# Graph attention stage of a GNN and mixture-of-experts kernel: row sums from two more columns of the weighting products, three banks of 342 columns, ELU and output base on ScalarE

## The chip, the cores and the metric

The kernel runs on one core of a Trainium2 chip. The metric is device microseconds of one execution. The kernel before took a median of 1848.27 us in three runs (1846.42 to 1851.27). Its profiled execution took 1849.12 us.

## The reference

1250 nodes of 1024 features pass through a two-layer graph network, a feed-forward block, a graph attention layer and a mixture of eight experts. Only the attention layer and what reads its output matter here:

```python
h = x @ W
al = h @ a_l; ar = h @ a_r
e = jnp.exp(-jax.nn.leaky_relu(al[src] + ar[dst], negative_slope=0.1))
rowsum = jax.ops.segment_sum(e, src, num_segments=N)
h_prime = jax.ops.segment_sum(e[:, None] * h[dst], src, num_segments=N)
x = x + jax.nn.elu(h_prime / (rowsum[:, None] + 1e-5))
...
x = layernorm(x)            # then x + x_normalised is the base of the output
normed = x * rsqrt(mean(x ** 2) + 1e-6) * norm_weight
logits = normed @ router_weight.T
```

`e` has one value for every edge; the kernel holds it as a dense matrix of 1250 x 1250, the edge function of two node scores times the count of edges between the two nodes. All products are float32, carried by pairs of a high part (float32r) and a rest.

## The kernel before

The program is a row of stages with a barrier between them: counting edges and the first projection, the dense stages, the attention stage, routing, and the experts. `attention_phase` is the attention stage. It goes over ten tiles of 125 nodes; every engine has its own program, written by hand as a `step(t, u, q)` for tile t, and `tiles` runs three steps unrolled, four in a loop and three unrolled. Nothing reorders the instructions: each engine takes them as written, and semaphores tie the engines together. u is t modulo 2, the buffer of a pair.

Edge weights are made two tiles ahead. GpSimd adds the two scores (`edge_z`, L1519), VectorE makes the leaky step (`edge_leaky`, L1609), ScalarE the exponential (`edge_exp`, L1551), VectorE multiplies with the counts (`edge_weight`, L1616), ScalarE copies the high part (`edge_high`, L1556), and VectorE subtracts it for the rest and adds up the rows (`edge_low`, L1620 and L1622). TensorE multiplies the weights with `gh` and `gl`, the high part and rest of h, in two halves of 512 columns, 30 products each (`half`, L1695 to L1697). Between the halves it sums the rows by one small product (L1703) and transposes the token of tile t-3 (`turn`, L1709); behind them it multiplies that token with the router (`route`, L1716).

After both halves ScalarE evicts them, scaled by the reciprocal of the row sum (L1577). VectorE takes the minimum (L1645), ScalarE the exponential of it (L1581), and VectorE adds twice (L1649, L1652), takes the statistics (L1655, L1659), and normalises (L1666) with a standard deviation that GpSimd made (L1525, L1527). ScalarE squares and accumulates the normalised row (L1588), GpSimd makes the second root (L1532, L1534) and the base of the output (L1536). VectorE makes the token one step later (L1630). SP loads counts and x and stores token and base, in an order written out as well.

## Time and profile before

| what | value |
|---|---|
| median of three runs | 1848.27 us |
| profiled execution | 1849.12 us |
| its span, first to last instruction | 1847.4 us |
| mean granted TensorE clock | 0.939 |
| attention stage, GpSimd's first to the routing stage's first load | 1162.7 to 1396.3 us |
| TensorE's first and last 512-wide product in it | 1182.0 and 1358.0 us |

The span is what the trace covers; the difference to the execution's time lies around it. A granted clock of 1 is 2.4 GHz, 0.5 is 1.2 GHz. In the rows, PE is TensorE, DVE VectorE, ACT ScalarE, POOL GpSimd, SP the engine that issues most DMAs. A row of the timeline gives start, duration, engine, line of the program and what is written from what; matmul rows overlap, so a product's cost is the distance between two starts. Idle time in brackets stands before the instruction, with the one that ended it.

### The profile page before, as it was taken

Reading aid. Unit: us, or ns where it says so; the run is one execution under the profiler, and the core shown is the slowest. Engines: PE = TensorE matmul, PEld = TensorE weight load, DVE = VectorE, ACT = ScalarE, POOL = GpSimd, SP = SyncE. Lnnn points to the kernel's source line nnn. Section 1 sums busy time; section 2 is a strip of 40 time slices with the busy share of each in tenths; the row PEclk is TensorE's granted clock in tenths of the full one; section 3 lists DMA queues with packets and bytes.
Section 4 is the critical chain, followed back from the end, with each engine's and each line's share of the span. In section 5 each row is a group of like instructions: output and inputs, shape, how many; then the busy total and the mean of one; then the engine's idle time right before and its main releaser. Section 6 shows DMA issues by size and latency. Waiting matters only on the chain. (4 is left out here: it accounts for less than half of the span.)

```text
span 1847.4 us, 23993 instructions
## 1 busy us (share of the span) xinstructions
PE 1589.5 (86%) x7651; PEld 1297.3 (70%) x7652; DVE 756.9 (41%) x1331; ACT 407.2 (22%) x635; POOL 436.3 (24%) x486
## 2 busy tenths in 40 slices
PE   1999998799998999999699699598870699869996
PEld 0677666577786877777588588486760598858995
DVE  7765663200032130000634455588766323443311
ACT  2112211200021130001201211223321244543421
POOL 5000000011115743222322000124333133332322
PEclk9999999799999999999899899799975699889998
DMA  3332322632345453333422310212223365556434
GB/s 119 100 106 90 113 96 86 222 106 96 116 165 203 175 206 127 140 128 133 156 94 86 115 37 19 89 67 106 110 98 108 140 178 168 162 160 231 86 77 79
DMA packets 60435, 225.99 MB, mean 122 GB/s; under 512 B 17005, under 2 KB 17773, under 8 KB 59241
## 3 DMA queue, kind: packets, MB, share of 16 engines
q1 hardware_dynamic: 42400, 159.43, 24.1%
q0 software_dynamic: 9744, 34.64, 8.1%
q10 hardware_dynamic: 8246, 31.31, 5.1%
q8 instruction: 28, 0.46, 0.1%
q14 instruction: 17, 0.14, 0.0%
HBM read 148.40 MB, written 76.98 MB: 122 GB/s over the span
## 5 line engine op out<-in xcount | busy, mean ns | idle before, releaser
L761 PE MATMUL dense_own<-wh,dense_xt 128*125 128x512 f32 x480 | 193.4, 403 | 0.3 <-issue 0.3
L763 PE MATMUL dense_own<-wh,dense_xt 128*125 128x512 f32 x480 | 190.3, 396 | 0.0
L762 PE MATMUL dense_own<-wl,dense_xt 128*125 128x512 f32 x480 | 190.1, 396 | 0.0
L334 PE MATMUL dense_agg<-gh,counts 125*125 125x512 f32 x400 | 159.9, 400 | 12.3 <-DVE dense_ident L301 10.3
L296 DVE TENSOR_TENSOR dense_y<-dense_own,dense_mean 125x512 f32<-125x512 f32 x40 | 25.9, 685 | 325.1 <-PE dense_own L343 307.2
L335 PE MATMUL dense_agg<-gl,counts 125*125 125x512 f32 x400 | 158.7, 397 | 0.0
L1311 PE MATMUL neigh_counted<-graph_hot_src,graph_hot_dst 128*125 128x416 f16 (+1 forms) x612 | 122.9, 355 | 13.9 <-DVE graph_hot_src L1253 13.9
L341 PE MATMUL dense_own<-wh,dense_xt 128*125 128x512 f32 x320 | 128.9, 403 | 6.0 <-DVE wl L138 5.2
L343 PE MATMUL dense_own<-wh,dense_xt 128*125 128x512 f32 x320 | 128.2, 401 | 0.0
L342 PE MATMUL dense_own<-wl,dense_xt 128*125 128x512 f32 x320 | 127.6, 399 | 0.0
L1311 PEld LDWEIGHTS neigh_counted<-graph_hot_src,graph_hot_dst 128*125 128x125 f16 x612 | 76.2, 139 | 59.9 <-DVE graph_hot_src L1253 42.2
L1253 DVE TENSOR_SCALAR graph_hot_src<-graph_node,graph_src 128x1250 f16<-128x1250 f16 x204 | 116.9, 573 | 0.0
L763 PEld LDWEIGHTS dense_own<-wh,dense_xt 128*125 128x125 f32 x480 | 89.7, 187 | 23.2
L761 PEld LDWEIGHTS dense_own<-wh,dense_xt 128*125 128x125 f32 x480 | 89.9, 187 | 22.1 <-issue 0.7
L762 PEld LDWEIGHTS dense_own<-wl,dense_xt 128*125 128x125 f32 x480 | 89.8, 187 | 21.6
L2316 PE MATMUL experts_gate_ps<-expert_up_w,expert_xt 128*128 x200 | 70.4, 352 | 32.8 <-DVE expert_down_w L2232 16.8
L334 PEld LDWEIGHTS dense_agg<-gh,counts 125*125 125x125 f32 x400 | 74.9, 187 | 32.5 <-DVE dense_ident L301 10.5
L1695 PE MATMUL att_acc<-gh,att_ph 125*125 125x512 f32 x200 | 82.0, 410 | 14.0 <-DVE att_pl L1620 14.0
L271 ACT ACTIVATE dense_mean<-dense_agg,dense_dinv 125x512 f32<-125x512 f32 x36 | 22.8, 684 | 305.8 <-PE dense_agg L335 303.8
L335 PEld LDWEIGHTS dense_agg<-gl,counts 125*125 125x125 f32 x400 | 74.8, 187 | 19.0
L1251 DVE TENSOR_SCALAR graph_hot_dst<-graph_node,graph_dst 128x125 f16 (+1 forms) x204 | 59.5, 292 | 55.4 <-PE neigh_counted L1311 40.7
L594 ACT ACTIVATE dense_xt<-dense_agg 128x500 fp32r<-128x500 f32 x60 | 32.0, 586 | 226.6 <-PE dense_agg L752 204.1
(305 smaller groups left out, 3332.3 us busy)
## 6 DMA issues: line engine op xcount, KB each, us to landing
expert_up_raw<-in_gate_up_t SPq DMA_DIRECT2D x8, 2816.0 KB, 10.2
dense_xt<-xt SPq DMA_DIRECT2D x20, 1000.0 KB, 5.1
counts<-counts_by_src SPq DMA_DIRECT2D x20, 610.4 KB
xt<-neigh_xt SPq DMA_DIRECT2D x10, 1000.0 KB, 10.1
xt<-dense_xt SPq DMA_DIRECT2D x10, 1000.0 KB, 7.3
dense_x<-x SPq DMA_DIRECT2D x20, 500.0 KB
dense_raw<-in_w_self ACTq DMA_DIRECT2D x16, 512.0 KB
expert_down_raw<-in_down_t SPq DMA_DIRECT2D x8, 1024.0 KB, 16.3
```

Source lines behind the costliest of these rows:

```text
L334: pe.matmul(d.agg[u][j][0:P, :], d.counts[:, k, :], d.gh[0:P, k, cols], start=k == 0, stop=False)
L335: ins = pe.matmul(d.agg[u][j][0:P, :], d.counts[:, k, :], d.gl[0:P, k, cols], start=False, stop=k == T - 1)
L341: pe.matmul(d.own[u][j][0:P, :], xt[:, 0, k, :], d.wh[:, k, cols], start=k == 0, stop=False)
L342: pe.matmul(d.own[u][j][0:P, :], xt[:, 0, k, :], d.wl[:, k, cols], start=False, stop=False)
L343: return pe.matmul(d.own[u][j][0:P, :], xt[:, 1, k, :], d.wh[:, k, cols], start=False, stop=k == K - 1)
L761: pe.matmul(d.own[u][j][0:P, :], d.xt[u][:, 0, k, :], d.wh[:, k, cols], start=k == 0, stop=False)
L762: pe.matmul(d.own[u][j][0:P, :], d.xt[u][:, 0, k, :], d.wl[:, k, cols], start=False, stop=False)
L763: return pe.matmul(d.own[u][j][0:P, :], d.xt[u][:, 1, k, :], d.wh[:, k, cols], start=False, stop=k == K - 1)
L1253: dve.tensor_scalar(hot_src[h][:, :], graph.node[:, :], graph.src[:, bass.ds(c * TILES + h, 1)], None, ALU.is_equal).then_inc(hot_ready, 1)
L1311: mm = pe.matmul(counted[0:P, j, 0:n], hot_dst[h][:, :], hot_src[h][:, at:at + n], start=False, stop=False)
L1695: pe.matmul(acc[u][j][0:P, :], ph[u][:, k, :], gh[0:P, k, cols], start=k == 0, stop=False)
L2316: pe.matmul(out[:, :], xt[:, 0, k, :], high, start=k == 0, stop=False)
```

## The change

Two columns are added to `gh` (1 and -1) and to `gl` (0), so that the weighting products deliver the row sum and its negative behind the 1024 columns of h. The 1026 columns are split into three banks of 342, of which the last, with the two sums, is multiplied first. Two buffers of three banks fill six of the eight banks; the logits move into a bank of the turned token, and `turn` now waits until they are read. ScalarE evicts each bank twice with a Relu, once scaled by the reciprocal (the positive part) and once by its negative (which gives the amount below zero), and takes the exponential of minus the latter. VectorE adds that less one to x, then the positive part. The token is made from x less its mean by VectorE and scaled by ScalarE one step later; ScalarE also makes the base, as a scale and a bias on x. Mean square and base scale come from mean and variance, by ten operations on one column on GpSimd, ahead of the next `edge_z`. The token of tile t-2 is turned in step t (before: t-3), and SP stores a token in the step of its tile. The diff, cut to its core (removed lines that are printed above are mostly left out):

```diff
-G_BYTES = T * D * 4
+DG = D + 2
+G_BYTES = -(-T * DG * 4 // 32) * 32
...
+    THIRD = DG // 3
+    BANKS = [2, 0, 1]
+    width = lambda b: THIRD if b < 2 else D - 2 * THIRD
...
-        sums = ps("sums", [128, 2])
-        logit_ps = ps("logit_ps", [128, EXPERTS])
+        acc = [[ps(f"acc{u}{b}", [128, 512]) for b in range(3)] for u in range(2)]
+        turned_banks = [ps(f"turned{r}", [128, 512]) for r in range(2)]
+        turned = [bank[:, 0:4 * P].rearrange("p (k n) -> p k n", n=P) for bank in turned_banks]
+        logit_ps = turned_banks[1][0:P, 4 * P:4 * P + EXPERTS]
...
-                    store_token(t - 1, 1 - u)
+                store_token(t, u)
...
+            for c, sign in enumerate((1.0, -1.0)):
+                pool.memset(eps_two[:, c:c + 1], sign * 1e-5).then_inc(made, 1)
+                pool.memset(gh[0:P, :, D + c:D + c + 1].bitcast(F32), sign).then_inc(made, 1)
+            pool.memset(gl[0:P, :, D:DG].bitcast(F32), 0.0).then_inc(made, 1)
+            pool.wait_ge(made, 11)
...
-                pool.tensor_tensor(x[u][:, :], x[u][:, :], y[u][:, :], ALU.add).then_inc(base_ready, 1)
...
+                mean, var = moments[u][:, 0:1], moments[u][:, 1:2]
                 pool.wait_ge(moments_ready, t + 1)
...
+                if not (fixed(t) and t < 2):
+                    pool.wait_ge(token_ready, t - 1)
+                    pool.wait_ge(base_ready, t - 1)
+                then(pool.tensor_tensor(var_part[u][:, :], var, eps[:, :], ALU.add))
+                then(pool.tensor_tensor(rstd[u][:, :], var_part[u][:, :], power[:, :], ALU.pow))
+                then(pool.tensor_tensor(meansq[u][:, :], var, rstd[u][:, :], ALU.mult))
+                then(pool.tensor_tensor(meansq[u][:, :], meansq[u][:, :], rstd[u][:, :], ALU.mult))
+                then(pool.tensor_tensor(meansq[u][:, :], meansq[u][:, :], eps_rms[:, :], ALU.add))
+                then(pool.tensor_tensor(rrms[u][:, :], meansq[u][:, :], power[:, :], ALU.pow))
+                pool.tensor_tensor(both[u][:, :], rstd[u][:, :], rrms[u][:, :], ALU.mult).then_inc(both_ready, 1)
+                then(pool.tensor_tensor(base_scale[u][:, :], rstd[u][:, :], one[:, :], ALU.add))
+                then(pool.tensor_tensor(mean_part[u][:, :], mean, rstd[u][:, :], ALU.mult))
+                pool.tensor_tensor(base_bias[u][:, :], zero[:, :], mean_part[u][:, :], ALU.subtract).then_inc(bias_ready, 1)
                 if not fixed(t) or t + 3 < T:
                     edge_z(t + 3, 1 - u)
...
+            def make_token(t, u):
+                act.wait_ge(both_ready, t + 1)
+                act.wait_ge(centred_ready, t + 1)
+                act.activation(token[u][:, :], token[u][:, :], ACT.Copy, scale=both[u][:, 0:1]).then_inc(token_ready, 1)
+            def make_base(t, u):
+                act.wait_ge(bias_ready, t + 1)
+                act.activation(x[u][:, :], x[u][:, :], ACT.Identity, bias=base_bias[u][:, 0:1],
+                               scale=base_scale[u][:, 0:1]).then_inc(base_ready, 1)
+            def evict(t, u, n):
+                b = BANKS[n]
+                cols = slice(b * THIRD, b * THIRD + width(b))
+                act.wait_ge(acc_ready, 3 * t + n + 1)
+                if n == 0:
+                    act.wait_ge(rtotal_ready, t + 1)
+                    if not (fixed(t) and t == 0):
+                        act.wait_ge(elu_ready, t)
+                        act.wait_ge(x3_ready, t)
+                act.activation(h[u][:, cols], acc[u][b][0:P, 0:width(b)], ACT.Relu, scale=rtotal[u][:, 0:1])
+                act.activation(low[:, cols], acc[u][b][0:P, 0:width(b)], ACT.Relu, scale=rtotal[u][:, 1:2]).then_inc(acc_free, 1)
             def step(t, u, q):
                 ahead = not fixed(t) or t + 2 < T
                 if ahead:
                     edge_exp(t + 2)
...
+                if not (fixed(t) and t < 3):
+                    logit(t - 3)
+                evict(t, u, 0)
+                if not (fixed(t) and t < 1):
+                    make_token(t - 1, 1 - u)
+                    make_base(t - 1, 1 - u)
+                if not (fixed(t) and t < 2):
+                    turn(t - 2)
                 if ahead:
                     edge_high(t + 2, u)
...
-                    logit(t - 3)
...
-                    turn(t - 2)
...
+                evict(t, u, 1)
+                evict(t, u, 2)
+                act.wait_ge(acc_free, 3 * t + 3)
+                act.activation(low[:, :], low[:, :], ACT.Exp, scale=-1.0).then_inc(exp_ready, 1)
...
+                dve.wait_ge(pl_ready, t)
+                if not (fixed(t) and t < 2):
+                    dve.wait_ge(acc_ready, 3 * t - 3)
                 dve.scalar_tensor_tensor(weight[:, :, :], e[:, :, :], LARGEST, counts[u][:, :, :], ALU.min, ALU.mult).then_inc(weight_ready, 1)
             def edge_low(t, u):
                 dve.wait_ge(ph_ready, t + 1)
                 dve.tensor_tensor(pl[u][:, :, :], weight[:, :, :], ph[u][:, :, :].bitcast(F32), ALU.subtract).then_inc(pl_ready, 1)
-                dve.tensor_reduce(part_sum[u][:, :], weight[:, :, :].rearrange("p k s -> p s k"), AX.X, ALU.add).then_inc(part_sum_ready, 1)
...
             def step(t, u, q):
                 ahead = not fixed(t) or t + 2 < T
                 if ahead:
                     edge_leaky(t + 2, u)
...
+                dve.wait_ge(acc_ready, 3 * t + 1)
+                dve.tensor_tensor(total[u][:, :], acc[u][2][0:P, width(2):THIRD], eps_two[:, :], ALU.add).then_inc(total_ready, 1)
                 dve.wait_ge(total_ready, t + 1)
                 dve.reciprocal(rtotal[u][:, :], total[u][:, :]).then_inc(rtotal_ready, 1)
                 if ahead:
                     edge_weight(t + 2, u, q + 1)
...
                     edge_low(t + 2, u)
+                dve.wait_ge(x_loaded[u], 16 * q + 16)
                 dve.wait_ge(exp_ready, t + 1)
...
+                dve.scalar_tensor_tensor(x[u][:, :], low[:, :], -1.0, x[u][:, :], ALU.add, ALU.add).then_inc(elu_ready, 1)
                 dve.wait_ge(elu_ready, t + 1)
...
+                dve.tensor_tensor(x[u][:, :], x[u][:, :], h[u][:, :], ALU.add).then_inc(x3_ready, 1)
                 dve.wait_ge(x3_ready, t + 1)
...
                 dve.bn_aggr(moments[u][:, :], stats[u][:, :]).then_inc(moments_ready, 1)
...
+                dve.wait_ge(moments_ready, t + 1)
                 if not (fixed(t) and t < 2):
...
+                    dve.wait_ge(token_stored[u], 16 * q)
+                    dve.wait_ge(turned_ready, t - 1)
+                dve.scalar_tensor_tensor(token[u][:, :], x[u][:, :], moments[u][:, 0:1], nw_row[:, :],
+                                         ALU.subtract, ALU.mult).then_inc(centred_ready, 1)
...
+            pe.wait_ge(made, 11)
+            def third(t, u, n):
+                if n == 0:
                     pe.wait_ge(pl_ready, t + 1)
                 if not (fixed(t) and t < 2):
...
+                    pe.wait_ge(acc_free, 3 * t + n - 5)
+                b = BANKS[n]
+                cols = slice(b * THIRD, (b + 1) * THIRD)
+                out = acc[u][b][0:P, 0:THIRD]
                 for k in range(T):
...
+                    pe.matmul(out, ph[u][:, k, :], gh[0:P, k, cols], start=k == 0, stop=False)
+                    pe.matmul(out, ph[u][:, k, :], gl[0:P, k, cols], start=False, stop=False)
+                    ins = pe.matmul(out, pl[u][:, k, :], gh[0:P, k, cols], start=False, stop=k == T - 1)
                 ins.then_inc(acc_ready, 1)
...
             def turn(t, u):
                 pe.wait_ge(token_ready, t + 1)
                 pe.wait_ge(token_t_ready, t)
+                pe.wait_ge(logit_read, t)
                 for k in range(K):
                     ins = pe.transpose(turned[k // 4][:, k % 4, :], token[u][:, k * 128:(k + 1) * 128], ident[:, :])
                 ins.then_inc(turned_ready, 1)
             def route(t):
                 pe.wait_ge(token_t_ready, t + 1)
...
                 for k in range(K):
...
+                    ins = pe.matmul(logit_ps, token_t[:, k, :], router[:, k, :], start=k == 0, stop=k == K - 1)
                 ins.then_inc(logit_ready, 1)
             def step(t, u, q):
-                half(t, u, 0)
-                sum_of(t, u)
...
-                    turn(t - 3, 1 - u)
-                half(t, u, 1)
...
-                    route(t - 3)
+                third(t, u, 0)
+                if not (fixed(t) and t < 2):
+                    turn(t - 2, u)
+                third(t, u, 1)
+                third(t, u, 2)
+                if not (fixed(t) and t < 2):
+                    route(t - 2)
```

On TensorE, in step 7, this stands around the transposes. Before, with the second half behind them:

```order
L1696 MATMUL att_acc<-gl,att_ph_6406 125x512
L1697 MATMUL att_acc<-gh,att_pl_6408 125x512
L1703 MATMUL att_sums<-att_ones,att_part_sum_6426 125x2
L1709 MATMUL att_turned<-att_ident,att_token_6418 128x125 x8
L1695 MATMUL att_acc<-gh,att_ph_6406 125x512
L1696 MATMUL att_acc<-gl,att_ph_6406 125x512
```

In the change, behind the first of three thirds (att_ph and att_pl are the high part and rest of the edge weights):

```order
L1727 MATMUL att_acc<-gh,att_ph_6406 125x342
L1728 MATMUL att_acc<-gl,att_ph_6406 125x342
L1729 MATMUL att_acc<-gh,att_pl_6408 125x342
L1737 MATMUL att_turned<-att_ident,att_token_6417 128x125 x8
L1727 MATMUL att_acc<-gh,att_ph_6406 125x342
L1728 MATMUL att_acc<-gl,att_ph_6406 125x342
L1729 MATMUL att_acc<-gh,att_pl_6408 125x342
```

The transposes stand after a third of the tile's products instead of a half, two thirds are queued behind them, and the product for the row sums is gone.

On GpSimd, one step over a tile (step 0), from the statistics to the last operation of the step. Before:

```order
L1525 TENSOR_TENSOR att_rstd_6431<-att_moments_6439,att_eps 125x1
L1527 TENSOR_TENSOR att_rstd_6431<-att_rstd_6431,att_power 125x1
L1519 TENSOR_TENSOR att_z_6402<-att_al_row,scores 125x1250
L1532 TENSOR_TENSOR att_rrms_6433<-att_meansq_6435,att_eps_rms 125x1
L1534 TENSOR_TENSOR att_rrms_6433<-att_rrms_6433,att_power 125x1
L1536 TENSOR_TENSOR att_x_6410<-att_x_6410,att_y_6416 125x1024
```

In the change (att_z is the next edge sum):

```order
L1538 TENSOR_TENSOR att_var_part_6428<-att_moments_6444,att_eps 125x1
L1539 TENSOR_TENSOR att_rstd_6426<-att_var_part_6428,att_power 125x1
L1541 TENSOR_TENSOR att_meansq_6430<-att_moments_6444,att_rstd_6426 125x1
L1542 TENSOR_TENSOR att_meansq_6430<-att_meansq_6430,att_rstd_6426 125x1
L1543 TENSOR_TENSOR att_meansq_6430<-att_meansq_6430,att_eps_rms 125x1
L1544 TENSOR_TENSOR att_rrms_6432<-att_meansq_6430,att_power 125x1
L1545 TENSOR_TENSOR att_both_6434<-att_rstd_6426,att_rrms_6432 125x1
L1547 TENSOR_TENSOR att_base_scale_6436<-att_rstd_6426,att_one 125x1
L1548 TENSOR_TENSOR att_mean_part_6438<-att_moments_6444,att_rstd_6426 125x1
L1549 TENSOR_TENSOR att_base_bias_6440<-att_zero,att_mean_part_6438 125x1
L1521 TENSOR_TENSOR att_z_6402<-att_al_row,scores 125x1250
```

The edge sum moves from the third place of a step to the last, behind ten operations on one column, and the wide addition of the base is gone.

On ScalarE, step 7, from the edge exponential (att_e) on. Before:

```order
L1551 ACTIVATE att_e<-att_e 125x1250
L1577 ACTIVATE att_h_6415<-att_acc,att_rtotal_6430 125x512 x2
L1556 ACTIVATE att_ph_6406<-att_weight 125x1250
L1581 ACTIVATE att_low<-att_low 125x1024
L1567 ACTIVATE att_logit_rows<-att_logit_ps 125x8
L1562 ACTIVATE att_token_t<-att_turned 128x500 x2
L1588 ACTIVATE att_low,att_meansq_6436<-att_y_6417 125x1024
```

In the change:

```order
L1566 ACTIVATE att_e<-att_e 125x1250
L1582 ACTIVATE att_logit_rows<-att_turned 125x8
L1606 ACTIVATE att_h_6415<-att_acc,att_rtotal_6425 125x340
L1607 ACTIVATE att_low<-att_acc,att_rtotal_6425 125x340
L1588 ACTIVATE att_token_6416<-att_token_6416,att_both_6434 125x1024
L1592 ACTIVATE att_x_6410<-att_x_6410,att_base_bias_6440,att_base_scale_6436 125x1024
L1577 ACTIVATE att_token_t<-att_turned 128x500 x2
L1571 ACTIVATE att_ph_6406<-att_weight 125x1250
L1606 ACTIVATE att_h_6415<-att_acc,att_rtotal_6425 125x342
L1607 ACTIVATE att_low<-att_acc,att_rtotal_6425 125x342
L1606 ACTIVATE att_h_6415<-att_acc,att_rtotal_6425 125x342
L1607 ACTIVATE att_low<-att_acc,att_rtotal_6425 125x342
```

The copy of the logits moves from behind the ELU's exponential (att_low) to directly behind the edge exponential; the edge weights' high part (att_ph) moves behind the first eviction, token, base and the copy of the turned token, and two banks are evicted behind it.

## Rows read from the trace of the kernel before

**Rows 1.** The page: the span, and one group (mean ns behind the busy us)

```profile
span 1847.4 us, 23993 instructions
...
L334 PEld LDWEIGHTS dense_agg<-gh,counts 125*125 125x125 f32 x400 | 74.9, 187 | 32.5 <-DVE dense_ident L301 10.5
```

**Rows 2.** Four tiles: stretch, us, busy PE PEld DVE ACT POOL, PEclk, DMA, GB/s

```profile
1214.50:1296.00 81.50, 74.92 (x362) 60.79 (x361) 67.28 (x60) 27.13 (x38) 29.99 (x25) 0.98 0.27 101
```

**Rows 3.** Timeline of VectorE, four tiles (start, us, engine, line, out<-in)

```profile
1214.52 3.07 DVE L1616 SCALAR_TENSOR_TENSOR att_weight<-att_e,att_counts 125x1250 f32<-125x1250 f32 x1 [1.05 <-ACT att_e L1551]
...
1296.00 1.46 DVE L1616 SCALAR_TENSOR_TENSOR att_weight<-att_e,att_counts 125x1250 f32<-125x1250 f32 x1 [3.97 <-DMA att_counts<-counts_by_dst]
```

**Rows 4.** List of waits, attention stage (us in total, times, longest)

```profile
PE att_sums L1703 <- DVE att_total L1637: 11.7, 5, 3.3
```

**Rows 5.** Timeline of TensorE, 512-wide products, router product and transposes

```profile
1243.09 0.40 PE L1696 MATMUL att_acc<-gl,att_ph 125*125 125x512 f32 x1
...
1249.57 0.40 PE L1697 MATMUL att_acc<-gh,att_pl 125*125 125x512 f32 x1
...
1262.21 1.81 PE L1716 MATMUL att_logit_ps<-att_router,att_token_t 128*125 128x8 f32 x16
...
1272.59 1.05 PE L1709 MATMUL att_turned<-att_ident,att_token 125*128 125x125 f32 x8
```

**Rows 6.** Timeline of TensorE, 24 products of 352 columns in the expert stage

```profile
1466.02 0.33 PE L2316 MATMUL experts_up_ps<-expert_up_w,expert_xt 128*128 x1
...
1469.84 0.32 PE L2318 MATMUL experts_up_ps<-expert_up_w,expert_xt 128*128 x1
```

**Rows 7.** Groups by line, attention stage (busy us, mean ns | idle before)

```profile
L1519 POOL TENSOR_TENSOR att_z<-att_al_row,scores 125x1250 f32<-125x1250 f32 x10 | 22.8, 2288 | 7.7 <-ACT att_al_row L1546 6.3 <-DVE att_e L1609 1.4
...
L1655 DVE BATCH_NORM_STATS2 att_stats<-att_x 125x6 f32<-125x512 f32 x20 | 12.9, 685 | 0.3
...
L1556 ACT ACTIVATE att_ph<-att_weight 125x1250 fp32r<-125x1250 f32 x10 | 12.5, 1252 | 19.8 <-DVE att_weight L1616 19.8
L1577 ACT ACTIVATE att_h<-att_acc,att_rtotal 125x512 f32<-125x512 f32 x20 | 12.5, 676 | 1.4 <-PE att_acc L1697 1.4
...
L1652 DVE SCALAR_TENSOR_TENSOR att_x<-att_h,att_x 125x1024 f32<-125x1024 f32 x10 | 12.2, 1225 | 0.6
...
L1581 ACT ACTIVATE att_low<-att_low 125x1024 f32<-125x1024 f32 x10 | 10.5, 1047 | 5.3 <-DVE att_low L1645 5.3
...
L1659 DVE BATCH_NORM_AGGREGATE att_moments<-att_stats 125x2 f32<-125x12 f32 x10 | 2.0, 204 | 0.4
```

**Rows 8.** Groups by line and shape, same stretch, one narrow eviction

```profile
L1546 ACT ACTIVATE att_al_row<-att_acc 125x250 f32<-125x250 f32 x1 | 0.4, 386 | 0.0
```

**Rows 9.** Timeline of GpSimd, attention stage, and one row of VectorE

```profile
1266.13 1.22 POOL L1525 TENSOR_TENSOR att_rstd<-att_moments,att_eps 125x1 f32<-125x1 f32 x1 [10.73 <-DVE att_moments L1659]
...
1272.04 0.19 POOL L1532 TENSOR_TENSOR att_rrms<-att_meansq,att_eps_rms 125x1 f32<-125x1 f32 x1 [1.81 <-ACT att_low L1588]
1272.31 0.55 POOL L1534 TENSOR_TENSOR att_rrms<-att_rrms,att_power 125x1 f32<-125x1 f32 x1
...
1266.02 1.28 DVE L1630 SCALAR_TENSOR_TENSOR att_token<-att_y,att_rrms,att_nw_row 125x1024 f32<-125x1024 f32 x1
```

**Rows 10.** TensorE after an idle stretch, and two stretches (PEclk third from last)

```profile
1182.00 0.76 PE L1695 MATMUL att_acc<-gh,att_ph 125*125 125x512 f32 x1 [13.96 <-DVE att_pl L1620]
...
1185.02 0.39 PE L1696 MATMUL att_acc<-gl,att_ph 125*125 125x512 f32 x1
...
1182.00:1186.00 4.00, 4.00 (x12) 3.17 (x13) 3.66 (x2) 0.30 (x1) 0.00 (x0) 0.64 0.32 126
1373.00:1388.00 15.00, 10.75 (x48) 9.87 (x48) 4.79 (x3) 3.59 (x9) 4.27 (x5) 0.50 0.30 101
```

**Rows 11.** SP's queue at the stage's end

```profile
1379.57 0.26 SPq L1486 DMA_DIRECT2D out_rows<-att_x  x1
...
1394.21 0.26 SPq L1502 DMA_DIRECT2D logits<-att_logit_rows  x1
```

More of the change, by code:

```diff
@@ L1384, in attention_phase @@
         local = Map(nc, LOCAL_AT, name)
-        y = [local(f"y{u}", [P, D]) for u in range(2)]
         token = [local(f"token{u}", [P, D]) for u in range(2)]
@@ L1477, in step @@
             def step(t, u, q):
-                more = not fixed(t) or t + 2 < T
                 if not fixed(t) or t + 3 < T:
@@ L1482, in step @@
                     load_counts(t + 3, 1 - u)
-                if not (fixed(t) and t == 0):
-                    store_token(t - 1, 1 - u)
+                store_token(t, u)
                 sp.wait_ge(base_ready, t + 1)
                 sp.dma_start(node_rows(base, t), x[u][:, :]).then_inc(base_stored[u], 16)
-                if more:
+                if not fixed(t) or t + 2 < T:
                     sp.wait_ge(base_stored[u], 16 * q + 16)
@@ L1507, in _ @@
             pool.iota(square[:, :], pattern=[[1, P]], base=0, channel_multiplier=-1).then_inc(made, 1)
-            pool.memset(power[:, :], -0.5).then_inc(made, 1)
-            pool.memset(eps[:, :], 1e-5).then_inc(made, 1)
-            pool.memset(eps_rms[:, :], 1e-6).then_inc(made, 1)
-            pool.memset(ones[:, :], 1.0).then_inc(made, 1)
-            pool.wait_ge(made, 5)
+            for tile, value in ((power, -0.5), (eps, 1e-5), (eps_rms, 1e-6), (one, 1.0), (zero, 0.0)):
+                pool.memset(tile[:, :], value).then_inc(made, 1)
+            for c, sign in enumerate((1.0, -1.0)):
[3 more added lines that the diff above has]
+            pool.wait_ge(made, 11)
             pool.wait_ge(al_ready, 3)
@@ L1594, in _ @@
             logit(T - 3)
-            for t in (T - 2, T - 1):
-                turn(t)
-                logit(t)
+            turn(T - 2)
+            make_token(T - 1, 1)
+            make_base(T - 1, 1)
+            logit(T - 2)
+            turn(T - 1)
+            logit(T - 1)
         @block.vector
         def _(dve):
-            dve.wait_ge(made, 5)
+            dve.wait_ge(made, 1)
             dve.tensor_scalar(ident[:, :], square[:, :], 0.0, None, ALU.is_equal).then_inc(consts, 1)
+            dve.wait_ge(made, 11)
             def edge_leaky(t, u):
@@ L1620, in edge_low @@
                 dve.tensor_tensor(pl[u][:, :, :], weight[:, :, :], ph[u][:, :, :].bitcast(F32), ALU.subtract).then_inc(pl_ready, 1)
-                dve.tensor_reduce(part_sum[u][:, :], weight[:, :, :].rearrange("p k s -> p s k"), AX.X, ALU.add).then_inc(part_sum_ready, 1)
-            def make_token(t, u, q):
-                dve.wait_ge(rrms_ready, t + 1)
-                if not (fixed(t) and t < 2):
-                    dve.wait_ge(token_stored[u], 16 * q)
-                    dve.wait_ge(turned_ready, t - 1)
-                dve.scalar_tensor_tensor(token[u][:, :], y[u][:, :], rrms[u][:, 0:1], nw_row[:, :], ALU.mult, ALU.mult).then_inc(token_ready, 1)
             def step(t, u, q):
@@ L1713, in route @@
                 pe.wait_ge(token_t_ready, t + 1)
-                pe.wait_ge(logit_read, t)
                 for k in range(K):
-                    ins = pe.matmul(logit_ps[0:P, :], token_t[:, k, :], router[:, k, :], start=k == 0, stop=k == K - 1)
+                    ins = pe.matmul(logit_ps, token_t[:, k, :], router[:, k, :], start=k == 0, stop=k == K - 1)
                 ins.then_inc(logit_ready, 1)
             def step(t, u, q):
-                half(t, u, 0)
-                sum_of(t, u)
-                if not (fixed(t) and t < 3):
-                    turn(t - 3, 1 - u)
-                half(t, u, 1)
-                if not (fixed(t) and t < 3):
-                    route(t - 3)
+                third(t, u, 0)
[5 more added lines that the diff above has]
+                    route(t - 2)
             tiles(pe, step)
-            for t in range(T - 3, T):
+            pe.wait_ge(once, 32)
+            for t in range(T - 2, T):
                 turn(t, t % 2)
@@ L2377, in gnn_ffn_gnn_moe_kernel @@
     wl = place("wl", [128, K, D], F32R, WL_AT)
-    gh = place("gh", [128, T, D], F32R, GH_AT)
-    gl = place("gl", [128, T, D], F32R, GL_AT)
+    gh = place("gh", [128, T, DG], F32R, GH_AT)
+    gl = place("gl", [128, T, DG], F32R, GL_AT)
     counts = place("counts", [P, T, P], F32R, HANDED_AT)
```

81 lines of the change are left out of this document (19 added, 62 removed).

## The prediction

> **What bounds the kernel now.** The change touches the attention stage alone. Read first the page's span [rows 1], then the busy times of the four middle tiles of that stage [rows 2]: no engine is full. A tile takes (1296.00 - 1214.52) / 4 = 20.4 us from one edge weight to the fourth after it [rows 3]. The list of waits says who holds whom: TensorE stood still 11.7 us, in five tiles, for VectorE's total [rows 4]. So a tile's time is the length of a chain that goes round through VectorE, and an edit counts by what it does to that chain. I therefore followed the chain through the new code.
>
> **TensorE's work.** Sixty products of 512 columns become ninety of 342. Twenty-eight steps of a 512-wide product take 1249.57 - 1243.09 = 6.48, so 0.231 each [rows 5]; 23 steps of a 352-wide one take 3.82, so 0.166 [rows 6]. The line through both gives 0.162 for 342 columns (bounds 0.154, in proportion to 512, and 0.187, if a weight load of 0.187 sets the pace [rows 1]). A tile's weighting goes from 13.9 to 14.6. The Trainium skill ("TensorE: Matmul & The Clock Gate", section "Wait — 56ns, not 53.3ns?") has N / 2.4 GHz + 2.5 ns from one matmul to the next, by which 342 columns would be 0.145, an estimate, and the total below some 9 us less; the same rule makes 0.216 of 512 columns, where this trace has 0.231. The sum uses the measured line. With eight transposes (1.05) and the router product (1.81) [rows 5] TensorE has 17.4 us of work per tile, less than a tile takes now.
>
> **What VectorE sheds.** The reduction, the minimum and the normalisation go, three wide passes and about 6 of its 67.3 / 4 = 16.8 us a tile [rows 2], and on ScalarE the accumulating square. This is worth nothing unless the chain gets shorter, and it gets longer.
>
> **The new chain.** Call A the end of the last third of tile t-1 on TensorE. (1) VectorE's edge weight for t+1 waits for A: 1.46 [rows 3]. (2) ScalarE, standing at that tile's high part, copies it: 1.25 [rows 7]. (3) Only behind that copy are the second and third bank of t-1 evicted, four activations of 342 columns. A 250-column one takes 0.39 [rows 8], a 512-column one with a scale tile 0.68 [rows 7]; the line between gives 0.48, four are 1.9. (4) Exponential 1.05. (5) Two adds on VectorE, 2.45, statistics 1.29 and 0.20 [rows 7]. (6) GpSimd's ten one-column operations, all of which now stand ahead of the next edge sum z, where one addition and one power stood. Two powers at 0.55, seven others at 0.19, eight gaps of 0.08 where it waits for itself (1272.04 + 0.19 to 1272.31), and the first operation at 1.22 as now [rows 9]: 4.3. (7) z 2.29 [rows 7]. (8) VectorE's leaky step, the kind and width of link 1: 1.46. (9) ScalarE's exponential of it, the width of link 2: 1.25. (10) Directly behind that exponential ScalarE reads the logits of tile t-3. (11) TensorE's turn of tile t-2 waits for exactly this read, since the logits now share a bank with the turned token; queued behind it stand the second and third thirds of tile t: transposes 1.05 and 60 x 0.162 = 9.7, and the loop is closed at the end of tile t.
>
> Links 1 to 9: 1.46 + 1.25 + 1.9 + 1.05 + 3.94 + 4.3 + 2.29 + 1.46 + 1.25 = 18.9. With some 0.7 for the logit read and a dozen hops between engines (an estimate; the gap of 0.08 above is such a hop) it is 19.6 from A to the turn's release, and with 10.8 behind it 30.4 us a tile. TensorE reaches the turn after the router product and the first third, 1.81 + 4.86 = 6.7, and stands there 13 us.
>
> The first of the ten operations has two prices. Now it takes 1.22, while VectorE's token product, begun 0.11 before it, runs beside it; another addition without such company takes 0.19 [rows 9]. In the change a product of two tiles stands in the same place, behind one more wait, for VectorE's own moments; I keep 1.22. The Trainium skill ("SBUF — State Buffer", section "Who interferes with whom") says that a VectorE instruction with two SBUF inputs and a GpSimd one that reads SBUF shut each other out for a whole instruction, whoever starts first; the rows agree, and by it, with GpSimd first, the total would be 8 us less. That end stands in the range in any case: eight rounds at 1.03.
>
> **The stage added up** (times as in the trace). First product at 1182.0 as now [rows 10]; GpSimd's additional memsets of one or two columns lie under its wait for the score row. Tiles 0 to 2 take nine thirds, a turn and about 2 us for the first token: 1228.8. The chain of 19.6 already governs the other engines: tile 0 ends at 1196.6, so the weight of tile 3 comes at 1216.2, the exponential of tile 4 is done at 1235.6. Behind it ScalarE evicts a bank (0.95), makes token and base (1.1 each: a 1024-wide pass, 1.05, and a scale tile) and copies the turned token (1.1), so tile 0's router product starts at 1239.8, not 1228.8. From there the chain runs again without its first link: turn of tile 1 at 1258, tile 3 done at 1268.8. Tiles 4 to 7 at 30.4: 1390.4. From tile 8 on no edge work stands ahead, the logits are read early, and tiles 8 and 9 cost TensorE's 17.4 each: 1425.2. Tail: two evictions 0.95, exponential 1.05, adds and statistics 3.94, seven small operations 3.5, token 1.1, hops 0.5: the token's store starts at 1436.2. Now the first of the two last stores starts at 1379.57 and the logits go out at 1394.21, 14.64 later [rows 11]; the same two stores follow each other here, so 1450.8, 56.6 later than now.
>
> To this comes the clock. After an idle 14 us TensorE ran seven products in 3.02 instead of 1.62 us [rows 5, 10], with a granted clock of 0.64 over those first 4 us, so mostly at 1.2 GHz: 1.4 lost. Five turns (before the end of tiles 3 to 7) follow a wait of 11 to 13 us on the chain: 1.5 x 5 = 7.5 (bounds 0 and 3 each; a stretch broken all the time had 0.50 [rows 10]). Together 64.1 on the profiled run's 1849.12, which lies 0.85 above the median of the three: 1912.
>
> DMAs: the bytes stay, the tile is longer. SP now holds the token store ahead of the base store and the next x load, about 1 us; x and the counts are needed more than a tile after their issue. I cost this at nothing; without that slack it would be the 1 us a tile. The longer row pitch of gh (4104 bytes) is read by the dense stages too. No row shows such a pitch; I cost it at nothing, and 1% of the 800 neighbour products at 0.231, 2 us, either way.
>
> **Rivals.** (A) Faster: VectorE's relief decides, and TensorE is the bound. That needs the logit read within 6.7 us of A, not 19.6. Then 1182.0 + 145.8 (ten tiles) + 22.9 (eight turns and router products) + 11 + 14.6 = 1376, 18 us less than now: 1830. For it: VectorE is busy 67.3 of 81.5 us [rows 2] and sheds six of them. Against: nine links stand ahead of the read. 3%.
> (B) The turn's wait does not hold TensorE, the logits being read a tile earlier than I think. Then the chain closes at the edge weight: between the exponential and the high part ScalarE's eviction, token, base and copy (4.2) stand in place of the weight's 1.46, so 22.3 a tile. Router product of tile 5 at 1239.8 + 5 x 22.3 = 1351.3, two tiles of 17.4, tail 11, stores 14.6: 1411.7, 17.5 more than now: 1866. Against: the order of ScalarE's step, exponential ahead of logits. 7%.
> (C) The clock stays at 1.2 GHz, as each tile has 13 us of idle in it. Then a 342-wide product takes 0.43 x 342 / 512 = 0.29 [rows 10] and every tile some 8 us more, 80 in all in place of the 7.5: 1984. For it: 0.50 from 1373 to 1388. Against: it was back at 2.4 GHz by 1185.02, and each tile has 17 us of products in one piece. 4%.
>
> **How the numbers follow.** The forecast case has 86%. Its own bounds: first operation alone -8, products at 0.154 -4, both last stores landed in half the time -7, no clock loss -7.5: 1885. Products at 0.187 +14, 0.68 an eviction +5, 3 us of clock at each turn +7.5: 1939. Towards B and C I widen it to 1880 to 1944; A, B and C and the edges stay outside, under 2 in 10. A measurement of this kernel tells 0.3% (5.5 us) from no change. Faster is A, 0.03; same is a B that comes out short, 0.02; slower 0.95.
>
> **What would show it.** Right: the wait ahead of the transposes is the largest new one of the stage, 11 to 13 us in each of tiles 3 to 7, absent in 8 and 9, released by ScalarE's copy of the logits; edge weights 30 to 32 us apart there; ten small GpSimd rows between statistics and z, the first about 1.2; VectorE waiting for z; the granted clock low for some us after each wait. Wrong: transposes right behind the first third (A, B), a tile near 22 us (B), products 0.29 apart all along (C), or a loss outside the attention stage.

## The result and the profile after

The changed kernel takes 1916.7 us (median of four runs, 1915.6 to 1918.5), the kernel before 1848.6 on the same chip: 1.037 times as long, 95% interval 1.035 to 1.039. The profiled execution took 1915.6 us. Its first weighting product starts at 1183.8 and the logits go out at 1455.6, so the attention stage takes 271.7 us where it took 212.2 [rows 10, 11]: 59.5 of the 66.5 us between the two profiled executions are there.

The page's span, to be held against [rows 1]:

```profile
span 1913.6 us, 24657 instructions
```

The list of waits of the stage (us in total, times, longest), against [rows 4]:

```profile
DVE att_weight L1661 <- PE att_acc L1729: 75.4, 6, 14.5
PE att_turned L1737 <- ACT att_logit_rows L1582: 64.8, 7, 13.1
...
PE att_turned L1743 <- ACT att_token_t L1577: 12.6, 3, 10.3
...
DVE att_weight L1661 <- DMA att_counts<-counts_by_dst: 4.3, 1, 4.3
```

L1737 is the turn's transposes, and ScalarE's copy of the logits is what they wait for: 64.8 us, where TensorE's wait for the total was 11.7. The wait of 75.4 is no second loss: there VectorE stands for the end of a tile that TensorE itself began late.

One round of the loop in the timeline (start, us, engine, line, out<-in, in brackets the idle time before), with the edge weights one round earlier and three rounds later that the sum below uses:

```profile
1273.66 1.46 DVE L1661 SCALAR_TENSOR_TENSOR att_weight<-att_e,att_counts 125x1250 f32<-125x1250 f32 x1 [13.57 <-PE att_acc L1729]
...
1305.02 1.46 DVE L1661 SCALAR_TENSOR_TENSOR att_weight<-att_e,att_counts 125x1250 f32<-125x1250 f32 x1 [13.10 <-PE att_acc L1729]
1306.51 1.25 ACT L1571 ACTIVATE att_ph<-att_weight 125x1250 fp32r<-125x1250 f32 x1 [9.53 <-DVE att_weight L1661]
1307.67 0.53 ACT L1606 ACTIVATE att_h<-att_acc,att_rtotal 125x342 f32<-125x342 f32 x1
...
1309.54 1.06 ACT L1626 ACTIVATE att_low<-att_low 125x1024 f32<-125x1024 f32 x1
1310.70 1.23 DVE L1680 SCALAR_TENSOR_TENSOR att_x<-att_low,att_x 125x1024 f32<-125x1024 f32 x1 [1.44 <-ACT att_low L1626]
1314.55 0.20 DVE L1689 BATCH_NORM_AGGREGATE att_moments<-att_stats 125x2 f32<-125x12 f32 x1
1314.79 1.31 DVE L1695 SCALAR_TENSOR_TENSOR att_token<-att_x,att_moments,att_nw_row 125x1024 f32<-125x1024 f32 x1
1314.83 0.19 POOL L1538 TENSOR_TENSOR att_var_part<-att_moments,att_eps 125x1 f32<-125x1 f32 x1 [24.67 <-DVE att_moments L1689]
1315.10 1.40 POOL L1539 TENSOR_TENSOR att_rstd<-att_var_part,att_power 125x1 f32<-125x1 f32 x1
...
1318.83 2.29 POOL L1521 TENSOR_TENSOR att_z<-att_al_row,scores 125x1250 f32<-125x1250 f32 x1
1321.24 1.46 DVE L1651 SCALAR_TENSOR_TENSOR att_e<-att_z 125x1250 f32<-125x1250 f32 x1 [5.14 <-POOL att_z L1521]
1322.73 1.25 ACT L1566 ACTIVATE att_e<-att_e 125x1250 f32<-125x1250 f32 x1 [12.13 <-DVE att_e L1651]
1323.88 0.16 ACT L1582 ACTIVATE att_logit_rows<-att_turned 125x8 f32 x1
1324.19 1.90 PE L1737 MATMUL att_turned<-att_ident,att_token 125*128 125x125 f32 x8 [12.76 <-ACT att_logit_rows L1582]
...
1337.43 1.46 DVE L1661 SCALAR_TENSOR_TENSOR att_weight<-att_e,att_counts 125x1250 f32<-125x1250 f32 x1 [14.46 <-PE att_acc L1729]
...
1400.45 1.46 DVE L1661 SCALAR_TENSOR_TENSOR att_weight<-att_e,att_counts 125x1250 f32<-125x1250 f32 x1 [13.36 <-PE att_acc L1729]
```

Read from the edge weight at 1305.02 on, each row of the loop starts where the one it needs ends (VectorE's token product at 1314.79 stands beside the loop). The copy of the logits takes 0.16 us and needs nothing of what stands ahead of it in this list; it is last only because ScalarE does its instructions in order. From one edge weight to the fourth after it are 1400.45 - 1273.66 = 126.8 us, 31.7 a tile in place of 20.4 [rows 3].

The clock behind that wait, from the windows (stretch, us, busy PE PEld DVE ACT POOL, PEclk, DMA, GB/s):

```profile
1324.19:1326.19 2.00, 2.00 (x10) 2.00 (x11) 0.00 (x0) 2.00 (x4) 0.00 (x0) 0.50 0.00 0
1326.19:1328.19 2.00, 2.00 (x9) 2.00 (x9) 0.00 (x0) 1.84 (x3) 0.00 (x0) 0.50 0.21 59
1328.19:1332.00 3.81, 3.81 (x20) 3.81 (x20) 0.00 (x0) 0.00 (x0) 0.00 (x0) 0.75 0.32 105
1332.00:1337.40 5.40, 5.40 (x38) 5.40 (x36) 0.00 (x0) 0.00 (x0) 0.00 (x0) 1.00 0.24 95
```

After 12.8 us of standing still TensorE works at 1.2 GHz (0.50) and is back at 2.4 GHz some way into the next thirds, as after the idle stretch in [rows 10].

### The profile page after: what moved, and what is told of

Same layout as the page of the kernel before. It is cut to its first block and busy times, and to the rows that moved or that the text cites. A ratio compares the mean times of both kernels' runs of the same rounds, so it can differ in the third digit from the quotient of the medians.

```text
span 1913.6 us, 24657 instructions
## 1 busy us (share of the span) xinstructions
PE 1602.6 (84%) x7931; PEld 1338.6 (70%) x7932; DVE 695.7 (36%) x1301; ACT 433.3 (23%) x675; POOL 423.6 (22%) x542
## 5 line engine op out<-in xcount | busy, mean ns | idle before, releaser
L1727 PE MATMUL att_acc<-gh,att_ph 125*125 125x342 f32 x300 | 102.2, 341 | 14.0 <-DVE att_pl L1665 14.0
L1728 PE MATMUL att_acc<-gl,att_ph 125*125 125x342 f32 x300 | 100.0, 333 | 0.0
L1729 PE MATMUL att_acc<-gh,att_pl 125*125 125x342 f32 x300 | 99.6, 332 | 0.0
```

Of the source, the lines that this page charges most:

```text
L1727: pe.matmul(out, ph[u][:, k, :], gh[0:P, k, cols], start=k == 0, stop=False)
```

## The experiments

All ratios are to the kernel before, run on the same chip; the changed kernel has 1.037.

**The two links of the loop, one by one and together.** First the copy of the logits:

```diff
+                if not (fixed(t) and t < 3):
+                    logit(t - 3)
                 if ahead:
                     edge_exp(t + 2)
-                if not (fixed(t) and t < 3):
-                    logit(t - 3)
                 evict(t, u, 0)
```

> The changed kernel with one edit: ScalarE's step copies the logits of tile t-3 ahead of the exponential of tile t+2, not behind it. Theory (the turn of TensorE waits for a copy that is queued behind the whole chain through GpSimd's z and that exponential): the wait of 13 us ahead of the transposes vanishes, the chain closes at the edge weight instead, a tile takes 22 to 23 us instead of 31.7, the five losses of clock go with the five long waits, and the time is about 1873 us (1864 to 1884), still slower than before. Rival 1 (the copy of the logits is only what was late last; another wait of the same length stands behind it): less than 10 us gained, above 1906. Rival 2 (TensorE's own work with 342 columns is the bound): the edit makes TensorE the bound at 17.4 us a tile, about 1830.

Measured: 1872.1 us, 1.0115 (1.0087 to 1.0144). Both rivals fall. The waits of the stage:

```profile
PE att_turned L1743 <- ACT att_token_t L1577: 25.9, 8, 11.8
DVE att_weight L1661 <- PE att_acc L1729: 20.6, 4, 8.8
...
DVE att_weight L1661 <- DMA att_counts<-counts_by_dst: 10.7, 3, 4.2
...
PE att_turned L1737 <- ACT att_logit_rows L1582: 4.9, 2, 4.2
```

64.8 us of waiting for the logits have become 4.9, and the edge weights stand 22.0 us apart. In three tiles VectorE now waits for the counts, 10.7 us in all, where the changed kernel had one such wait of 4.3.

Second, z of tile t+3 ahead of the ten one-column operations of GpSimd:

```diff
+                if not fixed(t) or t + 3 < T:
+                    edge_z(t + 3, 1 - u)
                 then(pool.tensor_tensor(var_part[u][:, :], var, eps[:, :], ALU.add))
...
-                if not fixed(t) or t + 3 < T:
-                    edge_z(t + 3, 1 - u)
```

> The changed kernel with one edit: GpSimd makes the edge sum z of tile t+3 ahead of its ten one-column operations, not behind them, still after the moments of tile t. Theory (the ten operations are a link of the loop, 4.0 us of the 31.7 of a tile): the loop is shorter by some 3 to 4 us in each of five to six tiles, 27.5 to 28.5 a tile, and the time about 1896 us (1890 to 1902). The wait ahead of the transposes shrinks from 13 to about 9 to 10 us. Rival (the operations run beside other work, the loop does not pass through them): no change, 1913 to 1919.

Measured: 1900.3 us, 1.0283 (1.0251 to 1.0315). The operations are a link, but less was gained than they last: 29.1 us a tile. GpSimd's timeline says where most of the rest went:

```profile
1311.55 3.27 POOL L1521 TENSOR_TENSOR att_z<-att_al_row,scores 125x1250 f32<-125x1250 f32 x1 [21.93 <-DVE att_moments L1689]
```

z itself now stands beside VectorE's token product and takes 3.27 instead of 2.29: of the 4.0 us one is paid back, and 2.6 a tile are gained; the last 0.4 is not accounted for.

> Both edits together: the logits copied ahead of the exponential, and z ahead of the ten operations. Theory (two links of loops that lie one behind the other: without the logit wait the loop through the edge weight is the longest, and z is in that too): about 18.5 to 19 us a tile and about 1857 us (1845 to 1868), near the kernel before. Rival (the two edits remove the same wait): no more than the better of the two alone gives.

Measured, both edits: 1862.6 us, 1.0072 (1.0048 to 1.0095). Alone they gain 44.6 and 16.4 us, together 54.1, so each has its own link: 20.2 us a tile, yet still slower than before. What is left is in the list of waits:

```profile
DVE att_weight L1661 <- DMA att_counts<-counts_by_dst: 32.4, 6, 7.7
```

**The longer rows alone.** The kernel before with `[128, T, D + 2]` for both tiles of projected rows:

> The kernel before with one part of the change alone: the two tiles of projected rows get rows of 1026 columns (4104 bytes) instead of 1024, of which the last two are not used. All stages that read or write these tiles have the new pitch, the attention stage is as before. Theory (the pitch is free; what the changed kernel loses outside the attention stage is the difference between single runs): 1848.6 us, within 2 us. Rival (the loss of some 1.8 us ahead of the attention stage, or all 6.6 us outside it, comes of the pitch): 1850.5 to 1855 us.

Measured: 1847.6 us, 0.9992 (0.9978 to 1.0006). The pitch costs nothing.

**The counts.** SyncE's order was: counts of t+3, token store, base store, wait for it, x load. The edit, made in the kernel with both edits, puts the last four one tile behind the counts:

```diff
+                if not (fixed(t) and t == 0):
+                    rest(t - 1, 1 - u, q - 1 + u)
+
+            def rest(t, u, q):
                 store_token(t, u)
```

> The kernel with both edits (logits ahead of the exponential, z ahead of the ten operations) and a third: SyncE issues the load of the counts of tile t+3 one tile's stores earlier, ahead of the token store, the base store and the x load of tile t-1, and not behind them. Theory (with the shorter loop the counts of the next edge weight come too late, since SyncE stands at the base store for some 9.5 us of landing before it issues the counts; VectorE waited 32 us in six tiles for them): the wait for the counts goes, the edge weight waits for the end of the tile on TensorE or for its own exponential, some 4 to 5 us less than with both edits, about 1858 us (1852 to 1861). Rival (the counts land late because the queue is full, not because they are issued late): the wait stays, 1862 us.

Measured: 1860.6 us, 1.0081 (1.0064 to 1.0097), no gain. The wait for the counts is gone, and in its place stands another of the same size (waits, to be held against the 32.4 above):

```profile
DVE att_weight L1666 <- PE att_acc L1734: 33.0, 6, 8.3
```

The expectation of a gain missed: the counts were late, but with them in time the tile is no shorter. What holds TensorE's end in their place was not followed further.

**Contention of GpSimd and VectorE.** The changed kernel with `dve.wait_ge(bias_ready, t + 1)` ahead of the token product:

> The changed kernel with one edit: VectorE's product of the token waits until GpSimd's ten operations are done, so that it runs beside z and not beside them. Theory from the trace (GpSimd's power took 1.40 us beside that product, 0.55 without): the ten operations take 3.1 us instead of 4.0, but z now runs beside the product; if the two share their time the loop is 0.9 us a tile shorter, about 4 to 5 us in all, 1912 us; if one shuts the other out for a whole instruction, z or the leaky step behind it come 1 us later than without the product and nothing is gained or a few us are lost, 1916 to 1922 us.

Measured: 1920.7 us, 1.0399 (1.0377 to 1.0421), with an interval that overlaps the changed kernel's; no gain. The timeline:

```profile
1316.69 0.55 POOL L1539 TENSOR_TENSOR att_rstd<-att_var_part,att_power 125x1 f32<-125x1 f32 x1
...
1319.57 2.29 POOL L1521 TENSOR_TENSOR att_z<-att_al_row,scores 125x1250 f32<-125x1250 f32 x1
...
1319.71 3.22 DVE L1696 SCALAR_TENSOR_TENSOR att_token<-att_x,att_moments,att_nw_row 125x1024 f32<-125x1024 f32 x1 [3.37 <-POOL att_base_bias L1549]
```

The power falls from 1.40 to 0.55; the product, begun 0.14 us behind z, takes 3.22 instead of 1.31 and ends 1.07 after z. In these rows the one that starts first is not slowed, and the other waits for all of it.

**Another order of the same work.** Beside the logits and the counts: z ahead of GpSimd's wait for the moments; on ScalarE

```diff
-                    make_base(t - 1, 1 - u)
...
-                if ahead:
-                    edge_high(t + 2, u)
+                if not (fixed(t) and t < 1):
+                    make_base(t - 1, 1 - u)
                 evict(t, u, 1)
                 evict(t, u, 2)
                 act.wait_ge(acc_free, 3 * t + 3)
                 act.activation(low[:, :], low[:, :], ACT.Exp, scale=-1.0).then_inc(exp_ready, 1)
+                if ahead:
+                    edge_high(t + 2, u)
```

and VectorE's `edge_low` behind the statistics.

> The changed computation in another order, to see what its shorter VectorE work is worth when the loop does not hide it: logits ahead of the exponential; the counts load ahead of the stores; GpSimd's z of tile t+3 ahead of its wait for the moments of tile t; ScalarE evicts the second and third bank and makes the ELU's exponential ahead of the copy of the high part, and turns the token ahead of the base; VectorE makes the low part behind the statistics. Theory (what made the change slow was only the order in which the loops pass through ScalarE and GpSimd; without the edge chain behind the statistics a tile takes about 17 to 18 us, TensorE's own work): the stage some 10 us shorter than in the kernel before, about 1838 us (1830 to 1846), faster than before. Rival (the change's additional work on ScalarE and GpSimd bounds the stage in any order): not below the kernel before, 1848 or more.

Measured: 1841.6 us, 0.9968 (0.9950 to 0.9986): below before, as the theory has it, by less than it has.

> As the reordered kernel (e6), but ScalarE evicts the second bank ahead of the turned token, the base and the token, and the third behind them. Theory (TensorE's own work of 17 us a tile is the bound by then, so the order on ScalarE decides little): within 4 us of the other order, 1835 to 1842 us. Rival (ScalarE's step is itself the loop): the token comes later by an eviction and the time is 8 us or more above the other order.

Measured: 1843.6 us, 0.9987 (0.9971 to 1.0003). The order of these steps on ScalarE decides little now. SyncE's queue in this kernel, and one row of its list of waits:

```profile
1269.47 0.66 SPq L1490 DMA_DIRECT2D out_rows<-att_x  x1
1287.85 0.28 SPq L1473 DMA_DIRECT2D att_x<-x  x1
```

```profile
DVE att_x L1684 <- DMA att_x<-x: 31.2, 5, 9.3
```

SyncE issues the x load when the base store has landed, 18.4 us later. The next two edits: the token store behind the x load, and then also the counts through ScalarE's queue (`act.dma_start` at the start of its step).

> The second reordered kernel (e8) with one edit: SyncE stores the base of a tile, waits for it to land, loads x of the tile after next, and only then stores the token. Theory (in both reordered kernels VectorE waits 31 to 35 us in all for x, since the base store lands 17 to 18 us after its issue among the token store and the counts load; the transfers' order is what sets the tile of 20 us there): the base lands earlier, the wait for x goes down to under 10 us, three to four tiles come down from 20 to 17 us, the stage from 197 to about 187 us, in all about 1833 us. Rival (610 + 3 x 500 KB per tile in 17 us is 124 GB/s, near the highest that any slice of this stage shows, 133 GB/s, so the amount is the bound and not the order): VectorE then waits for counts or TensorE for the token instead, within 4 us of e8.

Measured: 1835.7 us, 0.9938 (0.9914 to 0.9963). The wait for x is still 26.8 us where under 10 was expected, now in the last four tiles alone: there the base store still needs 14 to 18 us from its issue to the x load behind it.

> As e9, and the counts are loaded through ScalarE's DMA queue, issued at the start of its step, where they stand behind nothing. Theory (one queue does its transfers in turn, so the counts delay the base and x): 2 to 5 us below e9, about 1830 us. Rival (the 16 DMA engines are shared by the queues, and the amount is the bound): within 2 us of e9, whatever the queue.

Measured: 1831.8 us, 0.9909 (0.9885 to 0.9932). The two intervals overlap, so the step from the one to the other is not settled by the times; the traces differ clearly, since in the second the x load follows the base store within 10.7 us and no wait for x is left. Its tiles:

```profile
1266.30 1.46 DVE L1665 SCALAR_TENSOR_TENSOR att_weight<-att_e,att_counts 125x1250 f32<-125x1250 f32 x1 [6.37 <-PE att_acc L1734]
1283.06 1.46 DVE L1665 SCALAR_TENSOR_TENSOR att_weight<-att_e,att_counts 125x1250 f32<-125x1250 f32 x1 [6.37 <-PE att_acc L1734]
```

16.8 us a tile, TensorE's own work, and the stage takes 1373.1 - 1185.7 = 187.4 us, 25 less than before. The span is 17.9 us shorter, as this profile loses 3.7 us ahead of the stage and 3.2 behind it. This is the fastest of all, and the change's computation is in it.

**Order or less work?** The kernel before with z ahead of GpSimd's wait for the moments:

> The kernel before with one edit: GpSimd makes z of tile t+3 ahead of its wait for the moments of tile t, as in the reordered kernels. Theory (the reordered kernels are faster than the kernel before for the order and the shorter VectorE work together; the loop of the kernel before runs through VectorE, which is busy 16.8 of 20.4 us a tile): little to gain by this order alone, 1838 to 1849 us. Rival (order alone is what makes them faster): a tile comes down to 17 to 18 us and the time to 1825 to 1833 us.

Measured: 1845.3 us, 0.9985 (0.9975 to 0.9995), 19.8 us a tile: this part of the order alone gives the old kernel little. Its list of waits shows another holder there:

```profile
DVE att_weight L1616 <- DMA att_counts<-counts_by_dst: 16.6, 6, 3.6
```

Six edge weights wait for the counts, so what the old computation would take with the transfers reordered too is not shown by any run. And the fastest kernel with the old reduction put back behind `edge_low`:

> The fastest reordered kernel (e10) with VectorE's reduction of the weight put back beside its other work, 2.5 us a tile, its result unused. Theory (in that kernel TensorE's own work is the bound and VectorE waits 6.4 us in each tile for the end of TensorE's): hidden, within 3 us of 1832 us. Rival (VectorE's relief is what makes the shorter tile possible): the loop takes it up, 1.5 to 2.5 us a tile in eight tiles, 12 to 20 us more, 1844 to 1852 us.

Measured: 1846.4 us, 0.9986 (0.9974 to 0.9998), some 14 us above the kernel without it (0.9909). I expected it to be hidden; the rival, 12 to 20 us more, is what was measured. VectorE's timeline, two tiles:

```profile
1287.49 2.56 DVE L1673 TENSOR_REDUCE att_part_sum<-att_weight 125x125 f32<-125x1250 f32 x1
...
1291.16 1.45 DVE L1657 SCALAR_TENSOR_TENSOR att_e<-att_z 125x1250 f32<-125x1250 f32 x1
...
1309.78 1.45 DVE L1657 SCALAR_TENSOR_TENSOR att_e<-att_z 125x1250 f32<-125x1250 f32 x1
```

The reduction stands ahead of the leaky step, this ahead of ScalarE's exponential and all that is queued behind it, back to VectorE's adds: a loop of 18.6 us in these tiles, where without the reduction TensorE's 16.8 had been the longer one. That VectorE idled 6.4 us a tile at its edge weight was no room for 2.6 us at another place.

## Why the prediction came out right, and where its steps missed

- **The loop held.** From the end of a tile on TensorE to the release of the next turn four rounds took 19.7, 19.4, 19.7 and 19.3 us; 19.6 was said. Of the five waits ahead of the transposes, said to be 11 to 13 us, four lasted 12.7 to 13.1 and the first 7.7. That this copy of the logits is the closing link is shown by the first experiment: what it took away is what moved.
- **GpSimd's ten operations: the sum held, its makeup only in two tiles.** In eight of ten tiles the first took 0.19 and not 1.22, and the power behind it took 1.40 and not 0.55. In the other two it was as said:

```profile
1283.62 1.24 POOL L1538 TENSOR_TENSOR att_var_part<-att_moments,att_eps 125x1 f32<-125x1 f32 x1 [25.39 <-DVE att_moments L1689]
1284.93 0.55 POOL L1539 TENSOR_TENSOR att_rstd<-att_var_part,att_power 125x1 f32<-125x1 f32 x1
```

  There VectorE's token product had begun 0.08 to 0.09 us earlier, in the eight others 0.04 to 0.05. Either way it costs the chain about a microsecond, at one operation or the next: from the first operation to z are 4.0 or 4.3 us, 4.3 was said. The alternative drawn from the Trainium skill ("SBUF — State Buffer", section "Who interferes with whom") was that with GpSimd first the total falls by 8 us. The rule itself agrees with the runs (3.22 for the product behind z, 3.27 for z behind the product), but the 8 us do not follow: where the first operation was not held, the power behind it was, and clear of the small operations the same product met z (1920.7 us).
- **TensorE's work held.** Twenty-one steps of a 342-wide product take 1311.12 - 1307.82 = 3.30 us, 0.157 each. The line through two rows had 0.162, the rule of the Trainium skill ("TensorE: Matmul & The Clock Gate", section "Wait — 56ns, not 53.3ns?") 0.145; the row lies between. The fastest kernel, where TensorE waits for nothing in these tiles, has 16.8 a tile; 17.4 was said.
- **The clock's price held.** From transposes to the end of the tile five turns took 12.15, 11.68, 13.04, 12.14 and 11.83 us. Undisturbed it is 1.02 + 60 x 0.157 = 10.44, so they lost 8.6 in all; 7.5 was said.
- **The tail missed.** This term of the sum was 14.64 us from the last token store to the logits, taken over from the kernel before, where the base store stood ahead of the last token store [rows 11]; here the token store stands first. It measured 10.65:

```profile
1444.92 0.26 SPq L1477 DMA_DIRECT2D tokens<-att_token  x1
1446.05 0.26 SPq L1486 DMA_DIRECT2D out_rows<-att_x  x1
1455.57 0.26 SPq L1501 DMA_DIRECT2D logits<-att_logit_rows  x1
```

  That is 4.0 of the 4.6 us by which the stage came out shorter than forecast (59.5 for 64.1); tiles 4 to 9 up to that store were 2.0 shorter, the first four 1.3 longer. Why the two stores were through sooner is open.
- **Outside the stage the sum had nothing, and 6.7 of the 66.2 us between the two spans came there.** The prediction had named such a loss as a sign against it; in the total it made good the miss of the tail, and that is luck: the stage came out 4.6 us shorter than said, and yet the two profiled executions lie 66.5 us apart where 64.1 was said. 1.8 of it lie ahead of the first product, which stands anywhere from 1181.9 to 1189.7 in the thirteen other profiles, with old and new order alike, so this part is within the scatter. 4.8 lie behind the logits. The window from there to the end:

```profile
1455.60:1914.00 458.40, 355.66 (x1995) 330.85 (x1995) 166.48 (x262) 156.13 (x212) 133.24 (x178) 0.86 0.49 139
```

  In the kernel before TensorE was busy 351.5 us there with the same 1995 rows, at a granted clock of 0.88 where this one has 0.86: 4.2 us more of busy time for the same work, so most of it goes with the clock in the stages behind. Ten of eleven profiles of kernels with the changed computation have 456 to 459 us there, three with the old attention stage 453 to 455: hardly scatter alone. It is not the pitch, which by itself has 454, and the change does not force it, since the kernel with z first has 452. What sets it is open.
- **The DMAs at nothing: true of this kernel, and only of it.** One wait of 4.3 us for the counts is in the trace. The prediction's condition, that the counts are needed more than a tile after their issue, goes as soon as the tile is short: 32.4 us of waiting with both edits. It did not hold in the kernel before either, whose list of waits has, beside the 11.7 us for the total,

```profile
DVE att_weight L1616 <- DMA att_counts<-counts_by_dst: 11.2, 4, 4.0
```

  The counts of the edge weight at 1296.00 [rows 3] were issued at 1284.77 there, 11.2 us ahead in a tile of 20.4; so that tile was not the length of a chain of engines alone.
- **Rival B was a mechanism that exists.** It gave 22.3 us a tile and 1866 us for a turn that does not hold TensorE; the first experiment made it so and has 22.0 and 1872, though three of the edge weights there wait for the counts. It was no rival for this kernel, as the order of ScalarE's step decides.
- **VectorE's relief** was said to be worth nothing unless the loop gets shorter. It is not worth nothing in itself: with another order, one of its three passes alone, put back, costs some 14 us.

## What to carry to other kernels

A small instruction that needs little can hold the whole kernel when it is queued behind a long chain on an in-order engine and another engine waits for it: before two tiles share a bank, look at what stands ahead of the read that frees it. Follow the loop round all engines and add it up; busy shares said here that the change takes work away from a busy engine, the loop said 10 us a tile more, and 11 came. When the closing link is gone the next loop and the transfers show, so a good order has to be sought together with the edit, and idle time at one instruction is not room for work at another.

## What the runs showed of the hardware

A one-column operation of GpSimd can cost what VectorE has in hand at that moment. In the kernel with the reduction put back, a multiplication of 125x1, 0.19 us elsewhere, stood beside two VectorE passes, the token product and the leaky step (second row). Not every pass holds it: the first row stands beside the reduction (1287.49 to 1290.05) and takes no longer than usual.

```profile
1288.32 0.19 POOL L1546 TENSOR_TENSOR att_meansq<-att_moments,att_rstd 125x1 f32<-125x1 f32 x1
...
1290.17 2.50 POOL L1553 TENSOR_TENSOR att_mean_part<-att_moments,att_rstd 125x1 f32<-125x1 f32 x1
```

And in single profiles the stretch behind the logits (routing and experts), which no edit touched, took 452.3 to 459.3 us, at a granted clock of 0.88 in the shortest and 0.86 to 0.87 in the longest. These 7 us are more than several of the edits here moved.
